# Householder steps beside a mixture of experts: the row of v is spread from the masked column, and three copies move

## The diff under test

TensorE spreads the masked column (`xe[:, t, 0]`) over all partitions right behind the dot products, into the free half of the wide bank, where it spread v into the small bank behind `hh_v_ready` before. This spread waits for ScalarE's copy of the row product of the reflection before. ScalarE copies the row into one of two buffers, and in odd reflections and reflection 0 this copy stands ahead of the two gelus that came before it. VectorE sets the one element in which v differs from the column (position k + 1) after the copy. The products wait for v and for the copy together. In `vector_v` the reciprocal stands ahead of the half unit and the masked row, and three copies (V, e, xe) move there from `vector_w`.

```diff
     def tensor_dots(self, pe, s, n, tiles):
...
         last.then_inc(s["hh_dots"], 1)
+        if n:
+            pe.wait_ge(s["hh_p_row"], n)
+        for t in tiles:
+            last = nc.tensor.matmul(PS[:, self.wide, N + t * PT:N + (t + 1) * PT],
+                                    self.xe[:, t, 0:1].to_broadcast([PT, PT]), self.core.ident[:, :],
+                                    start=True, stop=True)
+        last.then_inc(s["hh_x_row"], 1)
 
     def tensor_rows(self, pe, s, n, tiles):
...
         pe.wait_ge(s["hh_v_ready"], n + 1)
-        for t in tiles:
-            last = nc.tensor.matmul(PS[:, self.small, t * PT:(t + 1) * PT],
-                                    self.vb[:, t:t + 1].to_broadcast([PT, PT]), self.core.ident[:, :],
-                                    start=True, stop=True)
-        last.then_inc(s["hh_v_row"], 1)
+        pe.wait_ge(s["hh_v_kept"], n + 1)
         for t in tiles:
             last = nc.tensor.matmul(PS[:, self.wide, c0:N], self.vb[:, t:t + 1].to_broadcast([PT, PT]),
                                     self.A[:, t, c0:N], start=(t == tiles[0]), stop=(t == tiles[-1]))
         last.then_inc(s["hh_rows"], 1)
-        pe.wait_ge(s["hh_v_kept"], n + 1)
...
-    def scalar_rows(self, act, s, n, tiles):
+    def scalar_x_row(self, act, s, n, tiles):
...
-        act.wait_ge(s["hh_v_row"], n + 1)
-        nc.scalar.activation(self.vrow[:, c0:N], PS[:, self.small, c0:N], ACT.Copy).then_inc(s["hh_v_kept"], 1)
+        act.wait_ge(s["hh_x_row"], n + 1)
+        nc.scalar.activation(self.vrow[:, n % 2, c0:N], PS[:, self.wide, N + c0:2 * N], ACT.Copy)\
+            .then_inc(s["hh_v_kept"], 1)
+
+    def scalar_p_row(self, act, s, n, tiles):
...
         act.wait_ge(s["hh_y_row_read"], n + 1)
         nc.scalar.activation(self.prow[:, c0:N], PS[:, self.wide, c0:N], ACT.Copy, scale=self.sc[:, 8:9])\
             .then_inc(s["hh_p_row"], 1)
...
                     for e in range(1 if red else 2, ALL):
+                        if red:
+                            red.scalar_x_row(act, s, 2 * e - 1, tiles)
                         gelus(e, range(0, 2))
                         if red:
-                            red.scalar_rows(act, s, 2 * e - 1, tiles)
+                            red.scalar_p_row(act, s, 2 * e - 1, tiles)
                         gelus(e, range(2, FK))
                         if red:
-                            red.scalar_rows(act, s, 2 * e, tiles)
+                            red.scalar_x_row(act, s, 2 * e, tiles)
+                            red.scalar_p_row(act, s, 2 * e, tiles)
...
     # vector_v, behind the update of A by w
         behind(c_half)
-        mark(v.tensor_scalar(col(self.uh), self.xe[:, ts, 1:2], sc[:, 3:4], None, ALU.mult))
+        dve.wait_ge(s["hh_root"], n + 1)
+        c_inv = mark(v.reciprocal(sc[:, 4:5], sc[:, 2:3]))
+        c_uh = mark(v.tensor_scalar(col(self.uh), self.xe[:, ts, 1:2], sc[:, 3:4], None, ALU.mult))
+        behind(c_inv)
+        c_two = mark(v.scalar_tensor_tensor(out=sc[:, 5:6], in0=sc[:, 0:1], scalar=sc[:, 4:5], in1=sc[:, 2:3],
+                                            op0=ALU.mult, op1=ALU.add))
         mark(v.tensor_tensor(col(self.am), at(self.A, 1), at(self.after, 1), ALU.mult))
-        dve.wait_ge(s["hh_root"], n + 1)
-        behind(mark(v.reciprocal(sc[:, 4:5], sc[:, 2:3])))
-
-        behind(mark(v.scalar_tensor_tensor(out=sc[:, 5:6], in0=sc[:, 0:1], scalar=sc[:, 4:5], in1=sc[:, 2:3],
-                                           op0=ALU.mult, op1=ALU.add)))
+        behind(c_two)
...
         mark(v.tensor_tensor(col(self.vm), col(self.vb), at(self.after, 1), ALU.mult))
+        dve.wait_ge(s["hh_v_kept"], n + 1)
+        mark(v.tensor_scalar(self.vrow[:, n % 2, bass.ds(k + 1, 1)], sc[:, 1:2], sc[:, 6:7], None, ALU.add))
+        mark(v.tensor_scalar(sc[:, 11:12], sc[:, 1:2], sc[:, 6:7], None, ALU.add))
         behind(c_t)
         mark(v.reciprocal(self.tau[:, bass.ds(k, 1)], sc[:, 7:8]))
         c_tau = mark(v.reciprocal(sc[:, 8:9], sc[:, 7:8]))
         behind(c_tau)
-        c_end = mark(v.tensor_scalar(sc[:, 9:10], sc[:, 8:9], 0.5, None, ALU.mult))
-        behind(c_end)
+        mark(v.tensor_scalar(self.V[:, ts, bass.ds(k, 1)], col(self.vb), 1.0, None, ALU.mult))
+        mark(v.tensor_scalar(self.e[:, bass.ds(k, 1)], sc[:, 6:7], -1.0, None, ALU.mult))
+        mark(v.tensor_copy(self.xe[:, ts, 1:2], at(self.upto, 1)))
+        behind(mark(v.tensor_scalar(sc[:, 9:10], sc[:, 8:9], 0.5, None, ALU.mult)))
...
     # vector_w
-        dve.wait_ge(s["hh_v_kept"], n + 1)
         dve.wait_ge(s["hh_rows"], n + 1)
...
-        mark(v.tensor_scalar(sc[:, 11:12], vrow_k, 1.0, None, ALU.mult))
...
-        mark(v.tensor_scalar(self.V[:, ts, bass.ds(k, 1)], col(self.vb), 1.0, None, ALU.mult))
-        mark(v.tensor_scalar(self.e[:, bass.ds(k, 1)], sc[:, 6:7], -1.0, None, ALU.mult))
-        v.tensor_copy(self.xe[:, ts, 1:2], at(self.upto, 1))
```

More of the change, by code:

```diff
@@ L2149, in gelus @@
                                                  bias=b1[:, e, k:k + 1]).then_inc(s["gelu_done"], 1)
+                    if red:
+                        red.scalar_x_row(act, s, 0, tiles)
                     gelus(0, range(0, 2))
                     if red:
-                        red.scalar_rows(act, s, 0, tiles)
+                        red.scalar_p_row(act, s, 0, tiles)
                     gelus(0, range(2, FK))
@@ L2161, in _ @@
                     for e in range(1 if red else 2, ALL):
+                        if red:
+                            red.scalar_x_row(act, s, 2 * e - 1, tiles)
                         gelus(e, range(0, 2))
                         if red:
-                            red.scalar_rows(act, s, 2 * e - 1, tiles)
+                            red.scalar_p_row(act, s, 2 * e - 1, tiles)
                         gelus(e, range(2, FK))
                         if red:
-                            red.scalar_rows(act, s, 2 * e, tiles)
+                            red.scalar_x_row(act, s, 2 * e, tiles)
+                            red.scalar_p_row(act, s, 2 * e, tiles)
                     if red:
-                        red.scalar_rows(act, s, 2 * ALL - 1, tiles)
+                        red.scalar_x_row(act, s, 2 * ALL - 1, tiles)
+                        red.scalar_p_row(act, s, 2 * ALL - 1, tiles)
                     ln_scalar(core, act, s)
@@ L2969 @@
     HH = 16
-    NAMES = ["hh_chain", "hh_column", "hh_dots", "hh_sum_ready", "hh_root", "hh_v_ready", "hh_v_row", "hh_v_kept", "hh_rows", "hh_y",
+    NAMES = ["hh_chain", "hh_column", "hh_dots", "hh_sum_ready", "hh_root", "hh_v_ready", "hh_x_row", "hh_v_kept", "hh_rows", "hh_y",
              "hh_y_row_read", "hh_p_row"]
@@ L2982, in __init__ @@
         self.t1, self.sc, self.half = sb("t1", [PT, NT]), sb("scalars", [PT, 16]), sb("half", [PT, 1])
-        self.vrow = sb("v_row", [PT, N + 2])
+        self.vrow = sb("v_row", [PT, 2, N + 2])
         self.junk, self.prow, self.nwrow = (sb(n, [PT, N]) for n in ("junk", "p_row", "nw_row"))
@@ L3016, in tensor_rows @@
         last.then_inc(s["hh_y"], 1)
-    def scalar_rows(self, act, s, n, tiles):
+    def scalar_x_row(self, act, s, n, tiles):
         nc, PS, c0 = self.core.nc, self.core.PS, tiles[0] * PT
-        act.wait_ge(s["hh_v_row"], n + 1)
-        nc.scalar.activation(self.vrow[:, c0:N], PS[:, self.small, c0:N], ACT.Copy).then_inc(s["hh_v_kept"], 1)
+        act.wait_ge(s["hh_x_row"], n + 1)
+        nc.scalar.activation(self.vrow[:, n % 2, c0:N], PS[:, self.wide, N + c0:2 * N], ACT.Copy)\
+            .then_inc(s["hh_v_kept"], 1)
+    def scalar_p_row(self, act, s, n, tiles):
+        nc, PS, c0 = self.core.nc, self.core.PS, tiles[0] * PT
         act.wait_ge(s["hh_y_row_read"], n + 1)
@@ L3077, in vector_w @@
         behind = lambda c: dve.wait_ge(s["hh_chain"], c)
-        vrow, yrow = self.vrow[:, c0:N], PS[:, self.wide, c0:N]
-        vrow_k, yrow_k = self.vrow[:, bass.ds(k + 1, 1)], PS[:, self.wide, bass.ds(k + 1, 1)]
-        dve.wait_ge(s["hh_v_kept"], n + 1)
+        vrow, yrow = self.vrow[:, n % 2, c0:N], PS[:, self.wide, c0:N]
+        yrow_k = PS[:, self.wide, bass.ds(k + 1, 1)]
         dve.wait_ge(s["hh_rows"], n + 1)
```

## The computation

```python
# layer 2's experts
for e in range(E):                                   # E = 8, H = 512
    h = jax.nn.gelu(xf @ W1[e] + b1[e], approximate=False)
    out = out + w_dense[:, e:e + 1] * (h @ W2[e] + b2[e])
...
# layer 3's graph
L_norm = d_inv_sqrt[:, None] * L * d_inv_sqrt[None, :]
_, U = jnp.linalg.eigh(L_norm)
```

## Baseline

| | us |
|---|---|
| median of 3 runs (lowest to highest) | 5830.82 (5827.23 to 5833.89) |
| the profiled execution's own time | 5827.95 |
| its span in the profile | 5826.1 |
| PE busy, whole span | 4259.3 (73%) |
| DVE busy, whole span | 3912.2 (67%) |
| ACT busy, whole span | 1856.0 (32%) |
| 2443 to 3385 us: PE / DVE / ACT busy of 942.0 | 819.6 / 757.1 / 267.0 |
| 3385 to 4330 us: PE / DVE / ACT busy of 945.0 | 801.6 / 783.2 / 288.9 |
| granted TensorE clock in these two stretches | 0.92 / 0.93 |

### One profiled run, no edit

How to read it: one execution, slowest core, us unless ns; L and a number is a source line. 1 busy time by engine, 2 the same in 40 slices (tenths; PEclk the granted TensorE clock), 3 DMA queues, 4 the chain that set the end, 5 groups by cost and what they waited for, 6 DMA issues and landing times. The chain is left out here.

```text
span 5826.1 us, 86145 instructions
## 1 busy us (share of the span) xinstructions
PE 4259.3 (73%) x25938; PEld 3244.5 (56%) x25938; DVE 3912.2 (67%) x18572; ACT 1856.0 (32%) x4781; POOL 720.5 (12%) x955
## 2 busy tenths in 40 slices
PE   6958888875997899888888888888860010675775
PEld 5746666653665788766666675656540010454564
DVE  6946666633786445487878788878879999344223
ACT  4634444322664455422222223323320000121232
POOL 1001111010000000011111110001010000146332
PEclk9979999988998999899989999999985555898998
DMA  1010000000000000000000000000000000001456
GB/s 35 1 33 1 1 1 1 1 2 9 1 1 25 22 1 1 1 1 1 1 1 1 1 1 1 1 1 1 1 1 0 0 1 0 1 28 45 152 166 190
DMA packets 84826, 107.57 MB, mean 18 GB/s; under 512 B 13064, under 2 KB 64912, under 8 KB 84368
## 3 DMA queue, kind: packets, MB, share of 16 engines
q1 hardware_dynamic: 75152, 82.89, 4.8%
q0 software_dynamic: 9216, 19.19, 0.9%
HBM read 78.68 MB, written 23.37 MB: 18 GB/s over the span
## 5 line engine op out<-in xcount | busy, mean ns | idle before, releaser
L2074 PE MATMUL PS<-xnT,l2f_w 128*128 128x512 f32 x1024 | 553.0, 666 | 0.0
L2079 PE MATMUL PS<-l2f_w,l2f_hT 128*128 128x128 f32 x4096 | 541.8, 289 | 7.0 <-DVE l2f_acc L2230 7.0
L2148 ACT ACTIVATE l2f_hT<-PS,l2f_b 128x512 f32<-128x512 f32 x512 | 351.3, 686 | 576.3 <-PE PS L2074 555.3
L2079 PEld LDWEIGHTS PS<-l2f_w,l2f_hT 128*128 128x128 f32 x4096 | 502.6, 201 | 7.5 <-issue 7.5
L3029 POOL TENSOR_TENSOR hh_scalars<-hh_scalars,hh_half 128x1 f32<-128x1 f32 x256 | 169.5, 662 | 1473.3 <-DVE hh_scalars L3040 1473.3
L1782 PE MATMUL PS<-l2g_hT,l2g_wih 128*128 128x128 f32 (+3 forms) x1152 | 304.6, 416 | 11.7 <-DVE l2g_hT L1918 11.7
L2074 PEld LDWEIGHTS PS<-xnT,l2f_w 128*128 128x128 f32 x1024 | 190.1, 207 | 138.2 <-issue 138.2
L1782 PEld LDWEIGHTS PS<-l2g_hT,l2g_wih 128*128 128x128 f32 x1152 | 220.0, 198 | 62.4 <-DVE l2g_hT L1918 19.8
L1838 ACT ACTIVATE l2g_gates<-PS,l2g_bias 128x128 f32<-128x128 f32 (+3 forms) x576 | 202.1, 424 | 157.6 <-PE PS L1788 120.3
L3003 PEld LDWEIGHTS PS<-ident,hh_v 128*128 128x128 f32 x768 | 114.0, 201 | 215.3 <-DVE hh_v L3056 202.9
L3003 PE MATMUL PS<-ident,hh_v 128*128 128x128 f32 x768 | 150.8, 308 | 98.0 <-DVE hh_v L3056 97.1
(11 more groups left out here) (689 smaller groups left out, 10790.0 us busy)
## 6 DMA issues: line engine op xcount, KB each, us to landing
l3f_pk<-L_ffn_pack_dram SPq DMA_DIRECT2D x71, 580.0 KB, 3.9
l3f_xs<-routed_rows SPq DMA_DIRECT2D x71, 132.0 KB, 2.2
l3f_yb<-routed_y SPq DMA_DIRECT2D x32, 256.0 KB, 4.4
l2f_w<-L_ffn_W_dram SPq DMA_DIRECT2D x16, 256.0 KB
out_dram<-x_resident SPq DMA_DIRECT2D x16, 256.0 KB, 4.4
l0f_inw<-L_ffn_hy_in_w_T_dram SPq DMA_DIRECT2D x1, 2336.0 KB, 8.4
routed_y<-l3f_y,l3f_slot POOLq DMA_INDIRECT x142, 3.5
routed_rows<-l3f_rows,l3f_at POOLq DMA_INDIRECT x128, 2.3
```

The lines of the kernel that those rows point to most:

```text
L2074: nc.tensor.matmul(PS[:, 2 + k, :], w1[:, e, k * PT:(k + 1) * PT], core.xnT[:, :], start=True, stop=True).then_inc(s["h_psum"], 1)
L2079: last = nc.tensor.matmul(PS[:, e_bank(e), t * PT:(t + 1) * PT], hT[:, e % 2, k, t * PT:(t + 1) * PT], w2[:, e, k, :], start=(k == 0), sto ...
L2148: nc.scalar.activation(hT[:, e % 2, k, :], PS[:, 2 + k, :], ACT.Gelu, bias=b1[:, e, k:k + 1]).then_inc(s["gelu_done"], 1)
```

## Forecast, written ahead of the run

TensorE and VectorE were taken to bind each other where the change acts; 58 us from the first half and 27 from the second, together 85, took 5830.8 to 5746 us, 8 times in 10 between 5700 and 5800.

## Timing with the edit

Change in run time: +0.82%.

The kernel after takes 5880.26 us (median of 4 runs, 5870.24 to 5883.5) against 5831.93 us for the kernel before (4 runs): a ratio of 1.0082, 95% interval 1.0067 to 1.0097. The profiled execution of the kernel after has a span of 5868.4 us, that of the kernel before 5826.1 us. The forecast was 5746 us.

The account below looks back on a forecast made before the run.

Parts of the forecast that it names:

- Three copies ... fall into a pause on even reflections: VectorE's three copies leave the way to the next column; on odd reflections, beside an expert's additions, costs about equal savings.
- The second half: Second half of the steps: the copy wait goes and part of the wait for v, half of 53.8 us, 27 us.
- The reciprocal ahead of the half unit: In `vector_v`, first half: the reciprocal takes the half unit's place and starts 0.21 us sooner, limited by GpSimd's root.
- The first half, even reflections 0.7 us and odd ones 0.2 us shorter: First half of the steps: about 0.9 us saved per pair of reflections, over 64 pairs, 58 us.
- The way to the other side: Early spread and ScalarE's column copy before its gelus hold TensorE up 0.2 us in each of 256 reflections: 5882 us.

## Afterwards

### Why the prediction was wrong

I forecast 5746 us, 85 us faster; the kernel became 48 us slower (5880.26 us against 5831.93). The main cause is the three copies (of V, e and xe). They were put behind the wait for the second reciprocal of `vector_v`, on the chain that VectorE walks from one column to the next; moved there alone, in the kernel before, they made it 5879.58 us, and with only that wait moved behind them the kernel after took 5808.33 us.

- **"Three copies ... fall into a pause on even reflections; on odd ones ... they cost about as much as they save": this step failed.** It holds only for the even reflections of the first half, where 1.10 us lay between the last scalar of `vector_v` and VectorE's use of the row product. In the odd ones, and in the whole second half, the copies cost far more than they saved. In `vector_w`, their old place, the copies start 0.06 us apart and fill the time in which a scalar is being made; taking them away shortens the way to the column by 0.05 us (odd reflections of the second half, from the row product's use to the next column: 1.58 us with the copies there and all else as after, 1.53 us in the kernel after). At their new place the stretch from v to the last scalar of `vector_v` is 1.40 to 1.44 us with them and 1.02 to 1.07 without: 0.38 us. The price has two parts. The wait leaves VectorE nothing to do until the reciprocal is done (the first copy starts 0.29 us after it). And each copy's address depends on k, the reflection's column, which a register holds: copies of the same size at fixed addresses, added at the same place with the three back in `vector_w`, made the stretch 1.23 us.
- **The second half: I took half of TensorE's waits, 27 us, as gain; it lost 68 us.** The step assumed that TensorE's waits for v (28.0 us) and for ScalarE's copy (25.8 us) set the pace there. The second did vanish. But VectorE's chain had hardly a pause: in an even reflection only 0.29 us lay between the last scalar and the row product's use, in an odd one the additions of an expert filled the time. So most of what lengthened that chain came out at the end: with the copies moved alone, in the kernel before, 0.38 us more from v to the last scalar made column to column 0.32 us longer in odd reflections and 0.18 in even ones. In the kernel after TensorE waited for the column instead, 109.6 us against 25.2. Column to column grew from 5.77 to 6.31 us (odd) and from 4.98 to 5.56 (even); over the 56 odd and 48 even reflections that the means cover this is 58 of the 68 us. The granted clock of the half fell from 0.93 to 0.89, and TensorE was busy 10 us longer with as many matmuls. The copies' price does not need that: moved alone, in the kernel before, they made the half 31.5 us longer at 0.93.

- **The reciprocal ahead of the half unit: I counted its earlier start in the first half as a gain and no loss in the second; in the whole the order cost time.** With the reciprocal first (the new order), it starts 0.11 us earlier in the first half, counted from VectorE's first reading of the dot products, and not 0.21; it then follows the end of GpSimd's root by 0.13 us. In the second half, where the update of A takes one instruction and not two, the half unit and the masked row used to run while VectorE waited for the root. Behind the wait they leave it bare (59.0 us of waiting against 10.3), and the reciprocal starts 0.09 to 0.13 us later. With the copies put back in `vector_w`, the kernel took 5834.68 us with the new order and 5803.01 us with the old one. VectorE's chain does not explain these 32 us, since the two halves' 0.1 us a reflection nearly cancel. They go with the granted clock: the four kernels with the new order had means of 0.873 to 0.879 over their runs, the three with the old one 0.881, and where the two kernels compared here both had 0.877, they took 5816.82 and 5818.06 us. Whether and how the order lowers the clock stays open.

- **The first half, even reflections 0.7 us and odd ones 0.2 us shorter, 58 us in all: the even term was near, the odd one had the wrong sign.** Column to column fell from 7.09 to 6.46 us in even reflections, as the row product follows v directly, but grew from 7.29 to 7.35 in odd ones, where the copies' 0.4 us ate what the rest saved (7.02 us with the copies put back). The half gained 23.4 us.

- **The way to the other side that I named, 5882 us, has the measured time but not its cause.** It had the spread and ScalarE's new order hold TensorE up. The spread alone, with the copies and the root's order as before, took 5803.01 us, 28 us less than before. That the number came out is luck.

Edit by edit, the medians are 5831 us before, 5803 with the spread, 5835 with the root's order too (at a lower granted clock), and 5880 with the copies too.

### What to carry to other kernels

A pause seen in a profile belongs to a place in the program: before work is moved into it, look at which wait stands ahead of that place, and put the work in front of the wait, not behind it. On an engine that walks a chain of tiny dependent instructions, work that waits for nothing costs least where it fills the time until one of them is done (here 0.06 to 0.10 us for three copies, against 0.38 behind the wait); taken away from there it can leave a bare wait. Two halves of a stage with the same code can be bound by different things, so each needs its own rows: here the same edit gained in the half where VectorE waited for the row product (76.5 us before) and lost in the half where it hardly did (1.8 us). And before a difference of 30 us between two kernels is put down to an instruction, compare their granted clocks: the ten runs of one kernel here lay 48 us apart, from 5813 us at 0.878 to 5861 us at 0.868.

### What was not expected of the hardware

In this kernel an instruction of VectorE whose address depends on a register costs more to start behind a wait than elsewhere. Three such copies needed 0.58 us from the reciprocal they stood behind to the next scalar, three at fixed addresses 0.37, and three with the register addresses ahead of the wait 0.25, while each of them is recorded with the same 0.14 to 0.15 us. In the trace the wait itself sits on the first copy's address instruction, which starts 0.18 us after the reciprocal. And behind a wait for GpSimd's root that VectorE meets with nothing in front, the reciprocal started 0.09 to 0.13 us later than behind one with two small instructions ahead of it, though the root started as soon and took as long (0.54 us) in both.
